# Feed-forward of a decoder layer: another algebra for the one-column scales of a row tile

### What does this kernel compute?

```python
def activation_quant(x):                       # EPS = 1e-5
    scale = 127.0 / clip(max(abs(x), axis=-1, keepdims=True), EPS, None)
    return clip(round(x * scale), -128.0, 127.0) / scale

def bit_linear(x, w):                          # weight_quant(w) is -1, 0 or 1 times one scale
    return einsum('bsh,oh->bso', activation_quant(x), weight_quant(w))

def subln(x, g):                               # LN_EPS = 1e-6
    return x * rsqrt(mean(square(x), axis=-1, keepdims=True) + LN_EPS) * g

gate = bit_linear(x, w_gate)                   # x: 2048 rows of 512 after a layer norm
up = bit_linear(x, w_up)                       # 2048 columns
activated = subln(up * square(relu(gate)), subln_weight)
y = bit_linear(activated, w_down)              # back to 512 columns
```

### What was edited?

The square root of 2048 is put into the one-column constants: the constant `w3` is divided by it, so that the factor `cf` carries it. ScalarE squares with the factor as its scale operand, so the partial sums are already those of the mean square, and epsilon is a fifth partial sum, written once. Thus `scale` no longer makes `cc` and `var`, and the root is taken of the sum. In `rows_scale` the clip and the division by 127 are one instruction and its reciprocal is the quantiser's scale; the two instructions that make `cf` leave it for a step `factor`, which stands in the tile's own turn between `greatest(t-1, 3)` and `rows_stats`. ScalarE's first square of a tile waits for `cf`.

```diff
+ROOT_FF = float(FF) ** 0.5
...
-        def square(t, n, after=True):
+        def square(t, n, r, after=True):
             wait(act, s_a, t, n + 1)
             if n >= 1:
                 wait(act, s_as, t, n)
             elif after:
                 wait(act, s_as, t - 1, IC)
                 wait(act, s_sm, t - 1, 1)
-            act.activation(asq[:], a[n % 2][:], ACT.Square, accum_out=ss[:, n:n + 1]).then_inc(s_as.sem, 1)
+            if n == 0:
+                wait(act, s_cf, t, 1)
+            act.activation(asq[:], a[n % 2][:], ACT.Square, scale=cf[r][:],
+                           accum_out=ss[:, n:n + 1]).then_inc(s_as.sem, 1)
 
         def rows_scaled(t):
...
-        def rows_scale(t):
+        def rows_scale(t, r):
             wait(dve, s_mx, t, 1)
-            nc.vector.tensor_scalar(cl[:], mx[:], Q_EPS, None, ALU.max).then_inc(s_cl.sem, 1)
-            wait(dve, s_cl, t, 1)
-            nc.vector.reciprocal(rc[:], cl[:]).then_inc(s_rc.sem, 1)
-            nc.vector.tensor_scalar(cx[:], cl[:], 1.0 / 127.0, None, ALU.mult).then_inc(s_cx.sem, 1)
-            wait(dve, s_rc, t, 1)
-            nc.vector.tensor_scalar(s127[:], rc[:], 127.0, None, ALU.mult).then_inc(s_s127.sem, 1)
+            nc.vector.tensor_scalar(cx[r][:], mx[:], Q_EPS, 1.0 / 127.0, ALU.max, ALU.mult).then_inc(s_cx.sem, 1)
             wait(dve, s_cx, t, 1)
-            nc.vector.tensor_scalar(cx2[:], cx[:], cx[:], w3[:], ALU.mult, ALU.mult).then_inc(s_cx2.sem, 1)
+            nc.vector.reciprocal(s127[:], cx[r][:]).then_inc(s_s127.sem, 1)
+
+        def factor(t, r):
+            nc.vector.tensor_scalar(cx2[:], cx[r][:], cx[r][:], w3[:], ALU.mult, ALU.mult).then_inc(s_cx2.sem, 1)
             wait(dve, s_cx2, t, 1)
-            nc.vector.tensor_scalar(cf_all[:, bass.ds(t, 1)], cx2[:], cx[:], None, ALU.mult).then_inc(s_cf.sem, 1)
+            nc.vector.tensor_scalar(cf[r][:], cx2[:], cx[r][:], None, ALU.mult).then_inc(s_cf.sem, 1)
...
         def first_turn():
+            factor(0, 0)
             chunk(0, 0, False)
...
-            rows_scale(2)
+            rows_scale(2, 0)
...
         def scale(t, r):
-            cf = cf_all[:, bass.ds(t, 1)]
             wait(dve, s_as, t, IC)
             nc.vector.tensor_reduce(sm[:], ss[:], AX.X, ALU.add).then_inc(s_sm.sem, 1)
-
-            nc.vector.tensor_scalar(cc[:], cf, cf, 1.0 / FF, ALU.mult, ALU.mult).then_inc(s_cc.sem, 1)
-            wait(dve, s_cc, t, 1)
-            wait(dve, s_sm, t, 1)
-            nc.vector.tensor_scalar(var[:], sm[:], cc[:], SUB_EPS, ALU.mult, ALU.add).then_inc(s_var.sem, 1)
             wait(dve, s_mb4, t, IC)
             nc.vector.tensor_reduce(mb[:], mb4[:], AX.X, ALU.max).then_inc(s_mb.sem, 1)
 
         def scale_b(t, r):
-            cf = cf_all[:, bass.ds(t, 1)]
             wait(dve, s_r4, t, 1)
-            nc.vector.tensor_scalar(cr[:], r4[:], cf, None, ALU.mult).then_inc(s_cr.sem, 1)
+            nc.vector.tensor_scalar(cr[:], r4[:], cf[r][:], None, ALU.mult).then_inc(s_cr.sem, 1)
             wait(dve, s_mb, t, 1)
             wait(dve, s_cr, t, 1)
-            nc.vector.tensor_scalar(bm[:], mb[:], cr[:], Q_EPS, ALU.mult, ALU.max).then_inc(s_bm.sem, 1)
+            nc.vector.tensor_scalar(bm[:], mb[:], cr[:], Q_EPS / ROOT_FF, ALU.mult, ALU.max).then_inc(s_bm.sem, 1)
             wait(dve, s_bm, t, 1)
             nc.vector.reciprocal(rb[:], bm[:]).then_inc(s_rb.sem, 1)
             wait(dve, s_rb, t, 1)
             nc.vector.tensor_scalar(qs[:], rb[:], cr[:], 127.0, ALU.mult, ALU.mult).then_inc(s_qs.sem, 1)
-            nc.vector.tensor_scalar(fd[r][:], bm[:], m.wmean[:, 2:3], 1.0 / 127.0, ALU.mult, ALU.mult
+            nc.vector.tensor_scalar(fd[r][:], bm[:], m.wmean[:, 2:3], ROOT_FF / 127.0, ALU.mult, ALU.mult
...
             greatest(t - 1, 3, 1 - r)
+            factor(t, r)
...
+                rows_scale(t + 2, r)
             greatest(t, 2, r)
...
+        nc.vector.memset(ss[:, IC:IC + 1], SUB_EPS).then_inc(c_eps.sem, 1)
+        nc.vector.tensor_scalar(w3r[:], m.wmean[:, 0:1], m.wmean[:, 0:1], m.wmean[:, 1:2], ALU.mult, ALU.mult
+                                ).then_inc(c_w3r.sem, 1)
+        dve.wait_ge(c_w3r.sem, 1)
+        nc.vector.tensor_scalar(w3[:], w3r[:], 1.0 / ROOT_FF, None, ALU.mult).then_inc(c_w3.sem, 1)
...
+        def sums_root(t):
+            inverse_root(r4, sm, s_sm, s_r4, t)
```

More of the change, by code:

```diff
@@ L1075, in ffn @@
     identb = sb("identb", [P, P], BF16)
-    half, w3 = sb("fhalf", [P, 1]), sb("w3", [P, 1])
+    half, w3r, w3 = sb("fhalf", [P, 1]), sb("w3r", [P, 1]), sb("w3", [P, 1])
     conv_part = sb("conv_part", [P, LB, P])
@@ L1080, in ffn @@
     xq32, xq = sb("xq32", [P, C])[:], two("xq", [P, C], BF16)
-    mx, cl, rc, s127, cx, cx2 = (sb(n, [P, 1]) for n in ("mx", "cl", "rc", "s127", "cx", "cx2"))
-    cf_all = sb("cf_all", [P, NT])
+    mx, s127, cx2 = (sb(n, [P, 1]) for n in ("mx", "s127", "cx2"))
+    cx, cf = two("cx", [P, 1]), two("cf", [P, 1])
     xqt = two("xqt", [P, CK, P], BF16)
@@ L1086, in ffn @@
     a = [t[:] for t in toep]
-    asq, ss = sb("asq", [P, C]), sb("ss", [P, IC])
+    asq, ss = sb("asq", [P, C]), sb("ss", [P, IC + 1])
     act_w = [m.big[:, 0:FF], m.big[:, FF:2 * FF]]
@@ L1092, in ffn @@
     mb4 = sb("mb4", [P, IC])
-    cc, sm, var, r4, cr, mb, bm, rb, qs = (sb(n, [P, 1]) for n in (
-        "cc", "sm", "var", "r4", "cr", "mb", "bm", "rb", "qs"))
+    sm, r4, cr, mb, bm, rb, qs = (sb(n, [P, 1]) for n in ("sm", "r4", "cr", "mb", "bm", "rb", "qs"))
     fd = two("fd", [P, 1])
@@ L1102, in ffn @@
     d_g = [sig(f"g_in{n}") for n in range(IC)]
-    c_half, c_w3, c_ident = sig("half"), sig("w3"), sig("ident")
+    c_half, c_eps, c_w3r, c_w3, c_ident = sig("half"), sig("eps"), sig("w3r"), sig("w3"), sig("ident")
     s_turned, s_x2, s_bn, s_mv, s_ve, s_rs, s_xn = (sig(n) for n in (
         "turned", "x2", "bn", "mv", "ve", "rs", "xn"))
-    s_mx, s_cl, s_rc, s_s127, s_cx, s_cx2, s_cf = (sig(n) for n in ("mx", "cl", "rc", "s127", "cx", "cx2", "cf"))
+    s_mx, s_s127, s_cx, s_cx2, s_cf = (sig(n) for n in ("mx", "s127", "cx", "cx2", "cf"))
     s_x32, s_xq = sig("x32"), sig("xq")
     s_g, s_u, s_rl, s_r2, s_a, s_as, s_w, s_mb4 = (sig(n, IC) for n in ("g", "u", "rl", "r2", "a", "as", "w", "mb4"))
-    s_sm, s_cc, s_var, s_r4, s_mb, s_cr, s_bm, s_rb, s_qs, s_fd = (sig(n) for n in (
-        "sm", "cc", "var", "r4", "mb", "cr", "bm", "rb", "qs", "fd"))
+    s_sm, s_r4, s_mb, s_cr, s_bm, s_rb, s_qs, s_fd = (sig(n) for n in (
+        "sm", "r4", "mb", "cr", "bm", "rb", "qs", "fd"))
     s_a32, s_a8, s_dn, s_fin = (sig(n) for n in ("a32", "a8", "dn", "fin"))
@@ L1353, in turn @@
             if after:
-                square(t - 1, 3)
+                square(t - 1, 3, 1 - r)
             relu(t, 1)
@@ L1358, in turn @@
             if not after:
-                square(t, 0, after)
+                square(t, 0, r, after)
                 ternary(H2 // 2 - 1, 2)
@@ L1362, in turn @@
             if after:
-                square(t, 0)
-            square(t, 1)
+                square(t, 0, r)
+            square(t, 1, r)
             relu(t, 3)
@@ L1367, in turn @@
                 quantise(t - 1, 1 - r)
-            square(t, 2)
+            square(t, 2, r)
         for i in range(EARLY, H2 // 2 - 1):
@@ L1378, in scalar @@
         schedule(turn, act.Fori)
-        square(NT - 1, 3)
+        square(NT - 1, 3, 1)
         for h in range(2):
@@ L1409, in rows_mean @@
             nc.vector.bn_aggr(mv[:], st[:]).then_inc(s_mv.sem, 1)
-        def rows_var(t):
-            wait(dve, s_mv, t, 1)
-            nc.vector.tensor_scalar(ve[:], mv[:, 1:2], LN_EPS, None, ALU.add).then_inc(s_ve.sem, 1)
         def rows_norm(t, to=xn):
@@ L1425, in rows_greatest, with rows_var @@
             nc.vector.tensor_reduce(mx[:], of, AX.X, ALU.max, apply_absolute_value=True).then_inc(s_mx.sem, 1)
-        def rows_scale(t):
+        def rows_scale(t, r):
             wait(dve, s_mx, t, 1)
-            nc.vector.tensor_scalar(cl[:], mx[:], Q_EPS, None, ALU.max).then_inc(s_cl.sem, 1)
-            wait(dve, s_cl, t, 1)
-            nc.vector.reciprocal(rc[:], cl[:]).then_inc(s_rc.sem, 1)
-            nc.vector.tensor_scalar(cx[:], cl[:], 1.0 / 127.0, None, ALU.mult).then_inc(s_cx.sem, 1)
-            wait(dve, s_rc, t, 1)
-            nc.vector.tensor_scalar(s127[:], rc[:], 127.0, None, ALU.mult).then_inc(s_s127.sem, 1)
+            nc.vector.tensor_scalar(cx[r][:], mx[:], Q_EPS, 1.0 / 127.0, ALU.max, ALU.mult).then_inc(s_cx.sem, 1)
             wait(dve, s_cx, t, 1)
-            nc.vector.tensor_scalar(cx2[:], cx[:], cx[:], w3[:], ALU.mult, ALU.mult).then_inc(s_cx2.sem, 1)
+            nc.vector.reciprocal(s127[:], cx[r][:]).then_inc(s_s127.sem, 1)
+        def factor(t, r):
+            nc.vector.tensor_scalar(cx2[:], cx[r][:], cx[r][:], w3[:], ALU.mult, ALU.mult).then_inc(s_cx2.sem, 1)
             wait(dve, s_cx2, t, 1)
```

(31 more changed lines are left out.)

### Where does the old version spend its time?

The page is one execution under the profiler, slowest core; times in us unless marked ns, Lnnn a source line. Parts: engine busy times, 40 slices in busy tenths (PEclk is TensorE's granted clock), DMA queues, the critical chain, the costliest instruction groups (busy, mean ns, idle before and its releaser), DMA issues.

```text
span 625.6 us, 9933 instructions
## 1 busy us (share of the span) xinstructions
PE 582.7 (93%) x2601; PEld 325.7 (52%) x2618; DVE 485.0 (78%) x942; ACT 459.0 (73%) x788; POOL 364.0 (58%) x330
## 2 busy tenths in 40 slices
PE   6799999999999998978999999999889999999996
PEld 5444454535453542456777777775334444444443
DVE  3628778787787884555787879988999989989964
ACT  1263767676677666348888888989988888888983
POOL 1042626262625445545777777875776777777763
PEclk9989999999999997999999999999999999999999
DMA  8794346556464737036565655654144354444331
GB/s 290 234 266 92 80 99 210 122 180 134 168 136 166 174 113 176 25 98 172 151 195 171 182 174 162 193 151 130 47 94 101 90 115 101 97 104 101 77 91 52
DMA packets 84797, 86.23 MB, mean 138 GB/s; under 512 B 42720, under 2 KB 58592, under 8 KB 84768
## 3 DMA queue, kind: packets, MB, share of 16 engines
q1 hardware_dynamic: 84768, 85.89, 49.7%
HBM read 51.71 MB, written 4.28 MB: 89 GB/s over the span
## 4 chain that ended last, share of the span: by engine, by line
PE 29%; DVE 11%; issue 5%; POOL 5%; DMA 3%; ACT 2%; DVEq 1%; POOLq 0%; SPq 0%; ACTq 0%
PE ps L842 22%; PE ps L1250 3%; PE ps L1262 3%; DVE toep L1475 2%; POOL big L1609 2%; DMA act8t<-ys 2%; DVE mb L1479 1%; DVE st L1404 1%; PE ps L1305 1%; DVE x_all L1399 1%; POOL ys L1617 1%; DVE ot L1513 1%; POOL r L1605 1%; DVE ps L1421 1%; DVE mx L1425 1%
## 5 line engine op out<-in xcount | busy, mean ns | idle before, releaser
L842 PE MATMUL ps<-kv,toep 128*128 128x288 f32 x640 | 157.3, 407 | 5.6 <-DVE big L887 2.6
L842 PEld LDWEIGHTS ps<-kv,toep 128*128 128x128 f32 x640 | 120.8, 190 | 41.4 <-issue 7.4
L1262 PE MATMUL ps<-wt,xqt 128*128 128x512 bf16 x496 | 116.7, 379 | 11.0 <-DVE toep L1475 10.1
L770 POOL TENSOR_TENSOR pts<-big 128x512 f32<-128x512 f32 x64 | 84.9, 1335 | 53.3 <-ACT big L483 53.1
L483 ACT ACTIVATE big<-ps,kscale 128x512 f32<-128x512 f32 x128 | 85.1, 686 | 37.7 <-PE ps L285 35.2
L1609 POOL TENSOR_TENSOR big<-toep,wst 128x512 f32<-128x512 f32 x64 | 82.9, 1298 | 44.3 <-DVE toep L1475 42.3
L1262 PEld LDWEIGHTS ps<-wt,xqt 128*128 128x128 bf16 x512 | 48.7, 98 | 71.5 <-DVE toep L1475 15.3
L285 PE MATMUL ps<-qx,kx 128*128 128x512 f32 x128 | 76.0, 619 | 6.5 <-DMA qx<-kv 4.6
L830 POOL TENSOR_TENSOR kv<-ctx 128x768 f32<-128x768 f32 (+1 forms) x32 | 52.6, 1644 | 28.2 <-PE ps L842 21.6
L646 DVE RECIPROCAL yt<-ps 128x256 f32<-128x256 f32 (+1 forms) x24 | 54.8, 2285 | 17.1 <-PE ps L307 17.1
L895 DVE TENSOR_REDUCE qo<-big 128x2048 f32 (+1 forms) x30 | 67.7, 2256 | 0.0
(11 more groups left out here) (138 smaller groups left out, 967.8 us busy)
## 6 DMA issues: line engine op xcount, KB each, us to landing
qx<-kv SPq DMA_DIRECT2D x128, 128.0 KB, 2.4
wst<-in_wall SPq DMA_DIRECT2D x12, 1024.0 KB, 6.5
wst<-in_wall SPq DMA_DIRECT2D x48, 256.0 KB, 3.5
toep<-krows SPq DMA_DIRECT2D x32, 256.0 KB, 3.6
ctx<-in_ctxt SPq DMA_DIRECT2D x32, 192.0 KB, 2.6
qo<-in_xt SPq DMA_DIRECT2D x8, 512.0 KB, 3.8
out_y<-ot SPq DMA_DIRECT2D x16, 256.0 KB, 2.3
conv_part<-qo SPq DMA_DIRECT2D x14, 256.0 KB, 2.8
```

Of the source, the lines that this page charges most:

```text
L770: nc.gpsimd.tensor_tensor(pts[:, n % 6, :], pt[:, 0, kv, gp * C:(gp + 1) * C], pt[:, 1, kv, gp * C:(gp + 1) * C], ALU.add).then_inc(s_ps.s ...
L842: mm = pe.matmul(m.ps[:, LB * r + lb, :].rearrange("p (b s) -> p b s", s=WIDE)[:, :, 0:PAIRS], m.toep[r][:, d * P:(d + 1) * P], m.kv[r][:, ...
L1262: mm = pe.matmul(bank[:, n % 2, :], xqt[r][:, k, :], wt[:, k, n * C:(n + 1) * C], start=(k == 0), stop=(k == CK - 1))
```

### How fast was the old version?

| | us |
|---|---|
| time, median of 3 runs (lowest to highest) | 628.34 (628.29 to 628.85) |
| span of the profiled execution | 625.6 |
| TensorE busy, 480 to 510 of the span (30 us) | 28.23 |
| VectorE busy, same stretch | 28.39 |
| ScalarE busy, same stretch | 25.61 |
| GpSimd busy, same stretch | 22.22 |

### Faster or slower?

New time over old: 1.0061, so slower.

| | before | after |
|---|---|---|
| time, median of 6 runs (lowest to highest), us | 628.9 (628.29 to 631.49) | 634.0 (632.51 to 635.14) |
| span of the profiled execution, us | 625.6 | 632.2 |
| VectorE busy, us, and instructions | 485.0, 942 | 478.2, 880 |
| ScalarE busy, us | 459.0 | 464.2 |

The change makes the kernel slower: a ratio of 1.0061, 95% interval 1.0034 to 1.0088, which of 628.9 us is 3.8 us more (2.1 to 5.5); the two medians lie 5.1 us apart, which that interval contains. The median lies above the forecast range. VectorE does 6.8 us less and 62 instructions fewer, and the program takes longer.

A forecast was written before the change was run, and what follows sets the result against it. The prediction took a loop over TensorE, ScalarE and VectorE to bound steady turns: +2.7 us for seven turns, about zero for turns 2 to 5, +0.5 last turn, -0.3 tail, about +2.8 together. It forecast 631.0 us, between 629.0 and 632.6.

The forecast's parts named there:

- The loop over three engines: Steady feed-forward turns: TensorE and ScalarE fix 8.3 of 11.52 us, VectorE's instructions between first and second product 3.05 us.
- Work removed where it is free: VectorE after the second product: two one-column instructions go, but the existing 0.52 us wait for GpSimd's root only grows.
- The price of a steady turn: One steady turn: column-factor pair costs +0.53 us between products, at most 0.15 us won before the first; about +0.4.
- Longer squares as slack: ScalarE's squares: the scale operand may lengthen them slightly, which ScalarE has slack for; no size given.
- Some seven turns have this form: Seven or so steady turns of the feed-forward each pay the price of about +0.4 us, together +2.7 us.
- about zero for the rest: Turns 2 to 5, with an extra reduction and bound by VectorE's total: the loop uses up the half microsecond saved.
- The last two intervals: End of the turns: the forecast had the last turn take +0.5 us on the chain.
- The tail: After the last turn: the forecast had it win back 0.3 us.
- The rival that VectorE's total bounds the turn: Some 13 turns: VectorE's instruction total is the bound, 0.5 us less in each, about 622 us; faster was given 0.12.

### Why the direction was right and the size was not

**The main cause.** The change makes the kernel 0.61% slower (0.34 to 0.88%) because the two instructions that make the column factor, 0.43 us together, were moved from a place where VectorE had time to one where it has none: between the first and the second product of a turn. This is shown from both sides. The kernel before with only this move took 635.93 us, 0.69% more than before (0.45 to 0.94%); the change with only this move taken back took 627.66 us, 0.58% less than before (0.31 to 0.86%). In the traces the stretch from first to second product is 3.49 us in the change and 3.06 us when the pair is put back.

**The loop over three engines: right, with a second limit that it did not name.** The forecast said that the end of a turn is set by a loop and not by VectorE's total of work. From the second product TensorE runs a group of matmuls, a down projection and the next gate; ScalarE makes relu and square of it; only then can the next first product run. In the change VectorE idles 0.67 us for that square, with four one-column instructions a tile fewer, and its 6.8 us less of busy time shortened nothing. Over five steady turns the kernel before took 57.48 us and the change with the pair put back 57.38 us: all that the new algebra removes is worth 0.02 us a turn. A second limit stands there: every second turn with the pair put back was about 11.7 us in place of 11.33, and in one of them the weights of the down projection were seen to wait 0.49 us for the transposed operand.

**Work removed where it is free: right.** VectorE's wait for GpSimd's root grew from 0.52 to 0.90 us, about the time of the two instructions taken out ahead of it. Ahead of the first product the forecast counted three one-column instructions that go or leave; the change has four, two that go and the pair that leaves. That changed nothing, since ScalarE's square sets the start there.

**The price of a steady turn: right, a little high.** Forecast was +0.53 for the pair and -0.15 ahead of the first product, about +0.4. Measured was +0.43, since a fixed output column starts the second instruction 0.30 us after the first and one chosen by a register 0.39 us after; and the gain ahead of the first product was 0.16 us in every second turn and about 0.01 us in the others, in which the product starts 0.21 us after ScalarE's square is through and not 0.03; what holds it for the rest was not followed. The mean is (59.18 - 57.48) / 5 = +0.34 us.

**Longer squares as slack: right.** The square with a pointer operand takes 714 ns and without one 622 ns. With plain squares five steady turns took 59.17 us, with the operand 59.18. For this the Trainium skill, on the page ScalarE: Activation LUTs, section "What ACT_TABLE_LOAD costs", states that each [128,1] pointer operand adds about 93 ns to an ACTIVATE; the trace agrees, with 92 ns. How large the slack is was not shown: with the pair behind the second product the first square waits 0.46 us for the factor and every second turn took some 11.7 to 11.8 us, but turns of 11.7 us also stood where the pair was put back and no square waited for it.

**The failed step: the sum, "Some seven turns have this form", with about zero for the rest.** The sum was +2.8 us; the traces show +4.4 us from the first turn's second product to the last turn's. The ratio of the times stands for 3.8 us (2.1 to 5.5), which does not rule out 2.8 by itself; the traces name the terms that were missed:

- The first two intervals, left out of the sum, grew by 0.46 and 0.40 us (9.68 to 10.14, 11.27 to 11.67). The pair stands between the products there too, and nothing was won ahead of the first product.
- The seven turns gave +3.0 us where +2.7 was forecast, and the four with the extra reduction +0.3 where nothing was. Two turns, one in each group, account for that: they grew by 0.90 and 0.41 us, in part because TensorE waited 0.43 and 0.61 us for transposed input rows that landed 3.2 and 3.4 us after issue in place of 2.4. Such late landings also stood in the turns of the three other kernels with the new algebra, one of them with the pair at its old place, and in those of neither kernel with the old algebra (2.5 us at most). So the pair's place does not make them. In each of them a DMA fetch of instructions ran during the transfer, as the last section tells; that points at a cause and does not show it.
- The last two intervals gave +0.33 and -0.17 us where +0.5 was forecast, and the three other turns with the extra reduction together -0.1: "about zero" held there.

The tail was forecast to win back 0.3 us. Its last root does start 0.26 us earlier after the greatest ahead of it (1.21 us before, 0.95 after), but the profiled tail was 1.4 us longer, as TensorE's granted clock fell to 0.57 in a stretch of 4 us after TensorE had idled 2.00 us and 0.84 us. Before, it idled 1.79 and 1.10 us and kept 1.00. One profile of each cannot say whether the change brings this: the kernel with the pair put back, which keeps the rest of the change, kept its clock (the same twelve matmuls 2.75 us), and the one with the pair behind the second product did not (4.44 us), after idle times like those of before; nor did the old algebra with the pair moved (5.16 us).

How far 634.0 us lies above the forecast is in part the spread between executions, and the runs cannot separate it: the forecast started from a median of 628.34 us over three runs, and 25 later runs of the same kernel had a median of 631.06 us, from 627.6 to 636.75.

**The rival that VectorE's total bounds the turn**, with about 622 us, is out: a VectorE busy for 28.39 of 30 us in the steady stretch looked like the limit, but hardly one of its microseconds was worth anything where the work was taken out. What stays open is the rest of the gain with the pair put back: its time lies 0.58% under that of before, some 3.6 us, and the turns of its trace show 0.4 us. The stages ahead of the turns, where the code is the same but for a few set-up instructions, ended at times 4.2 us apart over the six traces, so this rest need not belong to the change.

### What carries over to other kernels?

An engine that is 95% busy can still have all of its spare time in one or two places of the turn. Before instructions are moved or removed, close the loop: from one event through the engines that it releases back to the same event a turn later, and mark which stretch of an engine's program lies inside; only there does an instruction cost or save its own duration, and a small one moved in costs more than several taken out elsewhere bring. When the loss of a turn is multiplied up, count every turn in which the same stretch lies on the loop, the first ones too.

### What was not expected of the hardware?

A one-column instruction of VectorE that depends on the one before it started 0.30 us after it when it wrote to a fixed column, and 0.39 us after it when a register chose the column. A transposing transfer of 128 x 512 two-byte values within the core landed 2.4 to 2.5 us after its issue in 77 of the 84 cases in the turns of the six traces, and 3.2 to 3.4 us after it in seven. The records of DMA packets show what differs: in each of the seven an 8 KB fetch of instructions started 0.7 to 1.9 us after the issue, and in none of the 77 did a fetch start in that stretch. The transposing transfer of 128 x 2048 values landed after 4.2 to 4.7 us when no fetch ran during it; with a fetch that started in its last microsecond it landed after 4.4 to 5.2 us, and twice a 16 KB fetch started 1.38 and 1.95 us after its issue and it landed after 5.18 and 5.69 us. In the old algebra with the pair moved and in the change with plain squares, those were the turns of 12.60 and 12.64 us. No kernel moved a fetch alone, so that the fetch causes the delay is not shown. The time from the second product of the last turn to the last instruction varied from 18.27 to 21.05 us over the traces, with the clock that TensorE was granted for twelve matmuls there: 2.75 us in the fastest, 5.16 us in the slowest.
